# One TensorE wait per gate and up block of a mixture-of-experts kernel: on the product two blocks back, ahead of the gate

**Profiler page.** One profiled execution on the slowest core, in us unless ns is written; L12 is line 12 of the kernel. 1 busy time (PEld: TensorE's weight loads), 2 busy tenths in 40 slices (PEclk: granted clock), 3 DMA queues, 4 the chain that ended last, 5 costly groups with the idle time before them and its releaser, 6 DMA issues.

```text
span 656.3 us, 11283 instructions
## 1 busy us (share of the span) xinstructions
PE 648.9 (99%) x4061; PEld 561.5 (86%) x4061; DVE 452.1 (69%) x1263; ACT 242.9 (37%) x519; POOL 120.1 (18%) x197
## 2 busy tenths in 40 slices
PE   9999999999999999999999999999999999999998
PEld 4787888978888898998998998888887978889788
DVE  5977686767747477876867867867676775866553
ACT  5424233332424334444445434353333232323321
POOL 1213040332103323321322302201011010110100
DMA  7380020000000000000000000000100000000001
GB/s 245 129 256 6 1 69 29 1 0 0 0 0 1 0 2 0 1 1 1 1 1 1 3 0 2 0 1 1 33 1 32 21 11 32 0 32 0 32 1 65
DMA packets 17019, 16.72 MB, mean 25 GB/s; under 512 B 1744, under 2 KB 16464, under 8 KB 16976
## 3 DMA queue, kind: packets, MB, share of 16 engines
q1 hardware_dynamic: 15600, 14.33, 6.8%
q10 hardware_dynamic: 1376, 1.84, 0.9%
HBM read 11.96 MB, written 4.19 MB: 25 GB/s over the span
## 4 chain that ended last, share of the span: by engine, by line
PE 92%; DVE 5%; ACT 1%; issue 1%; POOL 0%; ACTq 0%; DVEq 0%; POOLq 0%
PE s L304 38%; PE q L735 20%; PE s L1346 8%; PE q L1373 8%; PE s L1294 3%; PE q L1294 3%; PE q L1360 3%; PE q L284 2%; PE q L275 2%; PE s L774 1%; PE q L317 1%; PE s L891 1%; PE q L293 1%; DVE moe_gu L584 1%; DVE moe_hid L590 1%
## 5 line engine op out<-in xcount | busy, mean ns | idle before, releaser
L304 PE MATMUL s<-xt_hi,gu_hi 128*128 128x512 f32 x384 | 124.2, 404 | 0.0
L304 PE MATMUL s<-xt_lo,gu_hi 128*128 128x512 f32 x384 | 121.0, 395 | 0.1
L304 PE MATMUL s<-xt_hi,gu_lo 128*128 128x512 f32 x384 | 120.6, 395 | 0.0
L584 DVE TENSOR_TENSOR moe_gu<-moe_sg,s 128x512 f32<-128x512 f32 x96 | 65.7, 684 | 77.1 <-PE s L304 46.8
L498 ACT ACTIVATE moe_h_hi<-moe_hid 128x512 fp32r<-128x512 f32 x96 | 60.7, 632 | 155.2 <-DVE moe_hid L590 154.2
L735 PE MATMUL q<-dn_hi,moe_h_hi 128*128 128x256 f32 x384 | 110.0, 287 | 1.0 <-DVE moe_h_lo L595 0.8
L735 PE MATMUL q<-dn_hi,moe_h_lo 128*128 128x256 f32 x384 | 107.9, 281 | 0.0
L735 PE MATMUL q<-dn_lo,moe_h_hi 128*128 128x256 f32 x384 | 107.7, 281 | 0.0
L304 PEld LDWEIGHTS s<-xt_lo,gu_hi 128*128 128x128 f32 x384 | 72.0, 188 | 17.7 <-DVE xt_lo L237 0.4
L304 PEld LDWEIGHTS s<-xt_hi,gu_lo 128*128 128x128 f32 x384 | 72.0, 187 | 17.6
L304 PEld LDWEIGHTS s<-xt_hi,gu_hi 128*128 128x128 f32 x384 | 68.3, 188 | 15.4 <-issue 0.5
(11 more groups left out here) (203 smaller groups left out, 1060.2 us busy)
## 6 DMA issues: line engine op xcount, KB each, us to landing
x<-in_x SPq DMA_DIRECT2D x7, 512.0 KB, 3.6
out<-x SPq DMA_DIRECT2D x7, 512.0 KB, 2.9
moe_raw_gu<-in_wq SPq DMA_DIRECT2D x3, 512.0 KB, 8.0
moe_raw_gu<-in_proj SPq DMA_DIRECT2D x3, 512.0 KB, 5.9
wq_proj<-in_w_down SPq DMA_DIRECT2D x1, 768.0 KB, 10.9
moe_raw_gu<-in_w_gate ACTq DMA_DIRECT2D x1, 640.0 KB, 7.1
moe_raw_gu<-in_w_up ACTq DMA_DIRECT2D x1, 640.0 KB, 9.1
wk<-in_wk SPq DMA_DIRECT2D x1, 512.0 KB, 3.9
```

Of the source, the lines that this page charges most:

```text
L304: last = self.nc.tensor.matmul(out, self.w[a][:, k, block_of], b[:, par, k, :], start=i == 0, stop=i == len(terms) - 1)
L584: nc.vector.tensor_tensor(gu[:, fb % 2, :], sg[:, fb % 2, :], up_ps[fb % 2], ALU.mult).then_inc(gu_done, 1)
```

**Starting point.**

| | before |
|---|---|
| median of 3 runs | 657.96 us (657.86 to 658.0) |
| the profiled execution: its own time, its span | 658.14 us, 656.3 us |
| busy share of the span: TensorE matmul, weight load | 99%, 86% |
| busy share: VectorE, ScalarE, GpSimd | 69%, 37%, 18% |
| chain that ended last: TensorE, VectorE, ScalarE, issue | 92%, 5%, 1%, 1% |

**Reference program.**

```python
def moe_forward(x, w_gate_router, w_gate_proj, w_up_proj, w_down_proj):   # 8 experts of 96 features
    scores = jnp.einsum('bsd,ed->bse', x, w_gate_router)
    topk_scores, topk_idx = jax.lax.top_k(scores, 2)
    topk_probs = jax.nn.softmax(topk_scores, axis=-1)
    weights = jnp.sum(topk_probs[..., None] * jax.nn.one_hot(topk_idx, E, dtype=x.dtype), axis=-2)
    gate = jnp.einsum('bsd,efd->bsef', x, w_gate_proj)
    up = jnp.einsum('bsd,efd->bsef', x, w_up_proj)
    hidden = jax.nn.silu(gate) * up
    return jnp.einsum('bsef,edf,bse->bsd', hidden, w_down_proj, weights)
...
x = x + 0.5 * _L0_ffn_ref(_layernorm(x), ...)
x = x + _L0_attn_ref(_layernorm(x), ...)
x = x + 0.5 * _L0_ffn_ref(_layernorm(x), ...)
```

**Change tried.** The gate product now waits for the gate-times-up product of two blocks back, which itself comes after that block's SiLU. The up product, which follows the gate product on TensorE, waits for nothing of its own.

```diff
             def gate(c, par, fb):
-                need(pe, silu_done, c * FB + fb - 1)
+                need(pe, gu_done, c * FB + fb - 1)
                 product(gate_ps[fb % 2], slice(fb * P, (fb + 1) * P), par).then_inc(gate_made, 1)
 
             def up(c, par, fb):
-                need(pe, gu_done, c * FB + fb - 1)
                 product(up_ps[fb % 2], slice(F + fb * P, F + (fb + 1) * P), par).then_inc(up_made, 1)
```

**After the run.** The edit hardly moved the run time (+0.14%).

| | before | after |
|---|---|---|
| median of 20 runs each | 658.03 us (657.39 to 658.75) | 658.90 us (657.89 to 660.11) |
| ratio to before | | 1.0014, 95% interval 1.0008 to 1.002 |
| profiled execution: its own time, its span | 658.14 us, 656.3 us | 658.59 us, 656.8 us |

A forecast was written before the change was run, and what follows sets the result against it. The prediction took TensorE, held by its own matmuls, as the bound where the change acts. It summed 657.96 us + 0 - 0 to 657.9 us, within 656.9 to 658.5.

The forecast's parts named there:

- The removed waits: Up product's wait on TensorE, taken away 96 times: satisfied when TensorE came to it, so its removal was put at 0 us.
- The gate's new wait: Gate block's wait for the later gate-times-up signal: 1.04 us of slack read at 89.97 to 91.01 us, so 0 us.
- The strongest way to slower: Gate block finding VectorE behind statistics or top-two search: slack overrun by 0.15 us in ten loop chunks, 659.5 us; slower 0.05.
- The sum: Whole kernel: 657.96 + 0 - 0, or 657.9 us, from the removed waits and the gate's new wait.
- about the same, within 2%: Whole kernel's time: the outcome "same", given a chance of 0.83, against 0.12 for faster and 0.05 for slower.

**Why the prediction was wrong.**

**The main cause.** The change makes a gate product wait for VectorE where it had waited for ScalarE. At two places near the start of the first mixture VectorE is behind (a chunk is 512 tokens, a block one gate and one up product of a chunk). Block 0 of the second chunk used to start at 31.30 us, and the VectorE product it now needs ends at 32.4 us, since VectorE does the top-two search of the next chunk before it. The block starts 1.15 us later, 0.6 us of which remain. Block 2 of the first chunk needs a product that stands behind the first chunk's top-two search; in four of the five profiled kernels with that block changed it waited for it, and lost about 0.3 us. With the change in these two blocks alone the kernel took 658.93 us against 658.09 before, as much as with all of it (658.90 against 658.03); with these two put back and the other 90 changed it took 658.25 us, again against 658.09.

**The removed waits were put at 0 us, since a satisfied wait showed no cost.** Right, though there are 92 of them and not 96. With the gate moved and the up product's waits kept, the time was 659.14 us, no different from the whole change within the noise, and from 48 to 641 us, where the loops run, the kernels before and after took 593.36 and 593.33 us.

**The gate's new wait was put at 0 us, from 1.04 us of slack between the product and the gate that needs it.** This step failed. The number was right for the stretch that was read, 88 to 91 us, and after the change the slack there is still 1.04 us. But it was taken for every block, and the opening chunk, whose order on VectorE is another, was left out: at its block 2 and at the block that follows its end the new wait cost some 0.3 us and 0.6 us. That the waits had no idle time before the change says only that the *old* signals were in time; it says nothing on a later signal. The trace of the kernel before held the answer: gate products starting at 17.33, 31.30 and 34.09 us, ahead of the ends at 17.51, 32.43 and 34.23 us of the products they would have to wait for. The third, late by 0.14 us, costs nothing that remains.

**The strongest way to slower was a gate that finds VectorE behind the top-two search, ten times in the loops, at 659.5 us, with 0.05 for slower in all.** The mechanism was the right one, the place and the count were not: not ten times 0.15 us in loop chunks, but once 0.6 and mostly once 0.3 us in the first two chunks. With the search put behind the VectorE product that block 0 of the second chunk needs, that product ended 1.3 us ahead of the block, the block did not wait, and the whole change ran in 658.10 us against 658.19 for the kernel before. So it is the order on VectorE that makes the new wait dear there.

**The sum.** 657.9 us should have been 658.0 + 0.6 + 0.3, or 658.9, above the range's upper end of 658.5; that the time would stay about the same, within 2%, was forecast and came out. That a wait of 1.15 us leaves only 0.6 was also in the trace: in the next 15 us of the kernel before, TensorE's weight loads waited for VectorE for 0.49, 0.20 and 0.35 us, and with TensorE coming later only 0.22 us of such waits is left.

**What stays open.** In the one profiled execution of the changed kernel block 2 of the first chunk did not wait; in the four other profiled kernels that have that block changed it did (0.51 to 0.53 us of weight-load idle). It goes with how long ScalarE waited for the late part of the up weights, whose low part VectorE makes ahead of that search: about 1.2 us in the six of all eight profiled executions in which VectorE's product ended too late for that block, 0.58 and 0.27 us in the two in which it ended 0.2 us ahead of it. Eight executions show a pattern and not a cause, and how often either happens in the timed runs was not measured. Nor was the kernel before tried with the search put behind that product, so no part of the 658.10 us can be told from a gain of that order itself: block 2 of the first chunk still waited in that run, and what made up for it may be that the weight loads of the first down products waited 0.32 us there and not 1.04.

**What to carry to other kernels.**

When a wait is moved to a later signal, take the end of the new signal and the start of the waiter for every pair, and first of all for those in the opening and closing stages, where the engines' order is written by hand; idle time on the old signal says nothing on this. Merging two satisfied waits into one saved nothing that could be measured here, so the two should stay apart wherever the later signal does not come ahead of the first waiter. Where starts differ between executions, compare the length of one stretch between two marked instructions, not the spans.

**What the runs showed of the hardware.**

A wait costs TensorE a little more than the idle time that its record shows. In an unbroken run of the gate and up products two successive matmuls, one row of the timeline, start 0.47 us ahead of the next two, and the weights load 0.23 us ahead of their matmul. In the kernel after, the pair held up by VectorE starts 1.65 us after the one before it (30.80 to 32.45 us), so 1.18 us late, for 1.02 us of idle. Its weight load and its matmul start together, and the next pair follows after 0.57 us (33.02). The 0.1 us more is probably the load that nothing hid, which no run separates: a gate or up product that follows transposes, with no wait, starts with the same 0.57 us (29.79 to 30.36 in the kernel before).

The wait shows in the idle column and not in the busy time: the group of 384 matmuls that start the products is busy for 124.2 us before and 124.3 us after, while its idle time goes from 0.0 to 1.0 us. The Trainium skill, "Perfetto Trace Analysis", section "Per-instruction lifecycle: what the profiler-reported window actually captures", says that on every engine the semaphore wait falls outside the window that a record shows; this trace agrees, with those numbers.
